# A four-layer graph network: the eight-head scores as extra columns of a projection, a matrix turned by block loads, and a new order of the tail work

### Which function is being tuned?

```python
def layer0(x, adj, w_self, w_neigh):
    s = where(adj.sum(1) > 0, adj @ x[:, 0], 0)
    return relu(x @ w_self.T + s[:, None] * w_neigh.sum(1)[None, :])
def layer1(x, adj, W, a):                       # 4 heads of 128
    h = heads(x @ W)
    e = leaky(h @ a1 [i] + h @ a2 [j])          # 0.2 below zero
    return elu(softmax(mask(e, adj)) @ h)
def layer2(h, adj, W_lin, attn_w):              # 8 heads of 64
    g = (h @ W_lin.T).reshape(n, 8, 64)
    e = leaky(einsum('nhd,d->nh', g, a_l)[i] + einsum('nhd,d->nh', g, a_r)[j])
    return softmax_over_j(mask(e, adj)) @ g
def layer3(x, adj, W_self, b_self, W_nb, b_nb, W_comb, b_comb):
    agg = mask @ x / maximum(deg, 1)
    return relu(concat([x @ W_self + b_self, agg @ W_nb + b_nb]) @ W_comb + b_comb)
x = layernorm(x + layer(x))                     # after each of the four
```

### What was edited?

1. Projection 2's matrix has 16 more columns, W_lin turned times the attention vector, so its product gives the scores. It is done in two banks of 272 and 256 columns, and VectorE copies scores and halves out of the banks. ScalarE has no part in it.
2. W_lin is no longer turned by TensorE and stored in layer 0. Sixteen loads bring it in blocks of 32, VectorE turns it within the blocks during chunk 1 of the attention, and makes the score columns during chunk 2.
3. The bias product and the head means: VectorE first adds up the four scaled rows per partition, and TensorE then does one matmul with ones for each bank in place of four. The bias product comes ahead of the last two fold products.
4. The stores of the folded matrices are waited for in later blocks.
5. In the z stage VectorE does one tail tile per z tile, and the turned tile's store is issued before the four loads of the next.
6. In layer 0 the products for the attention columns stand after `project0(1)`, and ScalarE's last square root is placed later.

```diff
+    def sum_bias(self, dve):
+        nc, terms = self.nc, self.bias_terms
+        dve.wait_ge(self.comb_in, 16 * K)
+        dve.wait_ge(self.bias_in, 32)
+        nc.vector.tensor_scalar(terms, self.comb[:, 0, :], self.bcol[:, 0:1], None, ALU.mult).then_inc(self.bias_summed, 1)
+        for c in range(1, K):
+            dve.wait_ge(self.bias_summed, c)
+            nc.vector.scalar_tensor_tensor(out=terms, in0=self.comb[:, c, :], scalar=self.bcol[:, c:c + 1], in1=terms,
+                                           op0=ALU.mult, op1=ALU.add).then_inc(self.bias_summed, 1)
+
     def bias_product(self, pe):
-        pe.wait_ge(self.bias_in, 32)
-        pe.wait_ge(self.fold_read, K - 1)
-        for c in range(K):
-            last = self.nc.tensor.matmul(self.banks[K % 2][:], self.bcol[:, c:c + 1].to_broadcast([P, P]), self.comb[:, c, :],
-                                         start=(c == 0), stop=(c == K - 1))
-        last.then_inc(self.bias_done, 1)
+        pe.wait_ge(self.bias_summed, K)
+        self.nc.tensor.matmul(self.bias_bank[:], self.ones[:], self.bias_terms, start=True,
+                              stop=True).then_inc(self.bias_done, 1)
...
             F.product(pe, 1)
             F1.tensor(pe, p_rho)
+            F.bias_product(pe)
             F.product(pe, 2)
             F.product(pe, 3)
-            F.bias_product(pe)
-            turn_w2()
-            pe.wait_ge(xsum_ready, 1)
+            pe.wait_ge(mean_summed, K)
             for half, bank in enumerate((p_h, p_h2)):
-                for k in range(K):
-                    last = nc.tensor.matmul(bank[:, 0:D // 2], xsum[:, k:k + 1].to_broadcast([P, P]), w1[half][:, k, :],
-                                            start=(k == 0), stop=(k == K - 1))
+                lo = half * (D // 2 + 2 * H)
+                last = nc.tensor.matmul(bank[:, 0:D // 2], ones[:], mean_terms[:, lo:lo + D // 2], start=True, stop=True)
             last.then_inc(hmean_done, 1)
...
+            F1.vector_arguments(dve)
+            F.sum_bias(dve)
+            dve.wait_ge(xsum_ready, 1)
+            nc.vector.tensor_scalar(mean_terms, w1x[:, 0, :], xsum[:, 0:1], None, ALU.mult).then_inc(mean_summed, 1)
+            for k in range(1, K):
+                dve.wait_ge(mean_summed, k)
+                nc.vector.scalar_tensor_tensor(out=mean_terms, in0=w1x[:, k, :], scalar=xsum[:, k:k + 1], in1=mean_terms,
+                                               op0=ALU.mult, op1=ALU.add).then_inc(mean_summed, 1)
+            F1.vector_rows(dve, p_rho, rho_rows)
...
     def sync_consts(self, sp):
-        sp.dma_start(self.w2[:], self.w2t).then_inc(self.consts_in, 16)
+        for k in range(K):
+            for r in range(4):
+                sp.dma_start(self.turning[k][32 * r:32 * r + 32, :].rearrange("p (c a) -> p c a", a=32),
+                             self.w_blocks[k, r]).then_inc(self.w2_in, 16)
         sp.dma_start(self.avec[:], self.attn_w.partition_broadcast(P)).then_inc(self.consts_in, 16)
+
+    def vector_matrix(self, dve, k):
+        dve.wait_ge(self.w2_in, 64 * K)
+        for i, lo, wide in self.halves:
+            self.nc.vector.transpose(self.w2[:, k, lo:lo + D // 2],
+                                     self.turning[k][:, i * D // 2:(i + 1) * D // 2]).then_inc(self.w2_ready, 1)
+
+    def vector_columns(self, dve, k):
+        nc, d, prod = self.nc, self.d, self.prod
+        dve.wait_ge(self.consts_in, 16)
+        dve.wait_ge(self.w2_ready, 2 * k + 2)
+        if k > 0:
+            dve.wait_ge(self.w2a_ready, k)
+        for a in range(2):
+            for i, lo, wide in self.halves:
+                at = a * D + i * D // 2
+                nc.vector.tensor_tensor(prod[:, at:at + D // 2].rearrange("p (h d) -> p h d", d=d),
+                                        self.w2[:, k, lo:lo + D // 2].rearrange("p (h d) -> p h d", d=d),
+                                        self.avec[:, a * d:(a + 1) * d].unsqueeze(1).to_broadcast([P, 4, d]),
+                                        ALU.mult).then_inc(self.prod_ready, 1)
+        dve.wait_ge(self.prod_ready, 4 * k + 4)
+        nc.vector.reduce_sum(self.w2[:, k, D // 2:D // 2 + 16], prod[:].rearrange("p (h d) -> p h d", d=d),
+                             AX.X).then_inc(self.w2a_ready, 1)
...
     def tensor(self, pe):
         nc, p_h, xT = self.nc, self.p_h, self.xT
-        pe.wait_ge(self.consts_in, 32)
+        pe.wait_ge(self.w2_ready, 2 * K)
+        pe.wait_ge(self.w2a_ready, K)
         for t in range(T):
             pe.wait_ge(self.xT_ready, t + 1)
-            if t >= 4:
-                pe.wait_ge(self.h_ready, t - 3)
-            for k in range(K):
-                last = nc.tensor.matmul(p_h[t % 4][:], xT[t % 2][:, k, :], self.w2[:, k, :], start=(k == 0), stop=(k == K - 1))
-            last.then_inc(self.h_done, 1)
-
-    def scalar(self, act, att):
-        nc, h, d, layer1 = self.nc, self.h, self.d, self.layer1
-        for t in range(T + 1):
-            n = AT1[-1] + t // 4
-            if n < T and t % 4 == 0:
-                layer1.scalar_rows(act, att, NCH - 1, n)
-            if t > 0:
-                act.wait_ge(self.h_done, t)
-                nc.scalar.copy(h[:, t - 1, :, 0:d],
-                               self.p_h[(t - 1) % 4][:].rearrange("p (h d) -> p h d", d=d)).then_inc(self.h_ready, 1)
-            if n < T and t % 4 == 1:
-                layer1.scalar_elu(act, n)
-            if n < T and t % 4 == 3:
-                layer1.scalar_norm(act, n)
+            if t >= 2:
+                pe.wait_ge(self.h_ready, 2 * t - 2)
+            for i, lo, wide in self.halves:
+                for k in range(K):
+                    last = nc.tensor.matmul(p_h[2 * (t % 2) + i][:, 0:wide], xT[t % 2][:, k, :], self.w2[:, k, lo:lo + wide],
+                                            start=(k == 0), stop=(k == K - 1))
+                last.then_inc(self.h_done, 1)
 
     def vector(self, dve, att):
-        nc, H, d, h, prod = self.nc, self.H, self.d, self.h, self.prod
+        nc, H, d, h = self.nc, self.H, self.d, self.h
         nc.vector.memset(h[:, :, :, d:d + 1], 1.0)
 
-        def head_scores(t):
-            dve.wait_ge(self.h_ready, t + 1)
-            for k in range(2):
-                nc.vector.tensor_tensor(prod[:, k * D:(k + 1) * D].rearrange("p (h d) -> p h d", d=d), h[:, t, :, 0:d],
-                                        self.avec[:, k * d:(k + 1) * d].unsqueeze(1).to_broadcast([P, H, d]),
-                                        ALU.mult).then_inc(self.prod_ready, 1)
-            dve.wait_ge(self.prod_ready, 2 * t + 2)
-            nc.vector.reduce_sum(self.scores[:, t, 0:2 * H], prod[:].rearrange("p (h d) -> p h d", d=d),
-                                 AX.X).then_inc(self.score_done, 1)
-            dve.wait_ge(self.score_done, t + 1)
+        def copy_h(t):
+            dve.wait_ge(self.h_done, 2 * t + 1)
+            nc.vector.tensor_copy(self.scores[:, t, 0:2 * H],
+                                  self.p_h[2 * (t % 2)][:, D // 2:D // 2 + 2 * H]).then_inc(self.score_done, 1)
+            for i in range(2):
+                dve.wait_ge(self.h_done, 2 * t + 1 + i)
+                nc.vector.tensor_copy(h[:, t, 4 * i:4 * i + 4, 0:d],
+                                      self.p_h[2 * (t % 2) + i][:, 0:D // 2].rearrange("p (h d) -> p h d", d=d)
+                                      ).then_inc(self.h_ready, 1)
 
         def body(t, b):
             dve.wait_ge(self.x_in[b], 32 * (t - b) + 64)
             if warm(t):
-                dve.wait_ge(self.h_done, t - 1)
+                dve.wait_ge(self.h_done, 2 * t - 2)
             nc.vector.transpose(self.xT[b][:].rearrange("p k c -> p (k c)"), self.xin[b][:]).then_inc(self.xT_ready, 1)
-            if warm(t):
-                head_scores(t - 2)
+            if t > 0:
+                copy_h(t - 1)
             if t == 0:
                 self.layer1.vector_denominators(dve, att, NCH - 1, AT1[-1], SIZE1[-1])
-            n = AT1[-1] + (t - 1) // 4
-            if t > 0 and n < T:
-                if t % 4 == 1:
+            n = AT1[-1] + t // 5
+            if n < T:
+                if t % 5 == 1:
                     self.layer1.vector_mean(dve, n)
-                elif t % 4 == 2:
+                elif t % 5 == 2:
                     self.layer1.vector_sum(dve, n)
-                elif t % 4 == 3:
+                elif t % 5 == 3:
                     self.layer1.vector_elu(dve, n)
...
+                        if c == 1 and j == 20:
+                            P2.vector_matrix(dve, head)
+                        if c == 2 and j == 20:
+                            P2.vector_columns(dve, head)
...
+            def store_xT(t):
+                sp.wait_ge(xT_ready, t + 1)
+                sp.dma_start(scr["x3T"][t], xT[t % 2]).then_inc(xT_out[t % 2], 16)
+
             for t in range(2):
                 load_blocks(sp, xin[t], x3_blocks[t], z_in[t])
+            for t in range(2):
```

(126 more changed lines are left out.)

27 lines of the change are left out of this document (12 added, 15 removed).

### What did one profiled run look like?

How to read it: one execution, slowest core, us unless ns; L and a number is a source line. 1 busy time by engine, 2 the same in 40 slices (tenths; PEclk the granted TensorE clock), 3 DMA queues, 4 the chain that set the end, 5 groups by cost and what they waited for, 6 DMA issues and landing times.

```text
span 2369.0 us, 42178 instructions
## 1 busy us (share of the span) xinstructions
PE 2306.8 (97%) x17985; PEld 1460.2 (62%) x17985; DVE 1808.0 (76%) x2229; ACT 771.7 (33%) x1879; POOL 180.9 (8%) x219
## 2 busy tenths in 40 slices
PE   8998999999999999899999999999999899999998
PEld 6665799999999993333333333333333344687786
DVE  6998488989899988699999999999999732122323
ACT  5676501222222333203333311333422201233333
POOL 0001000000000000000000000222210210000000
PEclk9999999999999999999999999999999999999999
DMA  9999310110101125403444444466554882111221
GB/s 272 339 328 289 101 33 22 34 38 31 41 28 38 46 54 92 120 16 81 95 94 95 94 90 112 95 145 141 121 126 79 222 221 77 48 54 54 85 76 62
DMA packets 261838, 248.12 MB, mean 105 GB/s; under 512 B 194144, under 2 KB 196632, under 8 KB 261267
## 3 DMA queue, kind: packets, MB, share of 16 engines
q1 hardware_dynamic: 221155, 151.31, 23.0%
q0 software_dynamic: 14672, 68.17, 13.6%
q10 hardware_dynamic: 25824, 25.96, 3.5%
HBM read 135.06 MB, written 48.13 MB: 77 GB/s over the span
## 4 chain that ended last, share of the span: by engine, by line
PE 40%; DVE 9%; DMA 4%; issue 2%; ACT 1%; SPq 0%; POOL 0%; DVEq 0%; POOLq 0%; ACTq 0%; PEldq 0%
PE a_acc L1479 22%; PE a_acc L1518 9%; DVE a_wgt L1371 6%; PE a_acc L1505 4%; DMA a_w_nb<-a_wgt 3%; PE a_pz L1518 3%; PE a_pz L1492 2%; ACT a_wgt L1598 1%; DVE a_turned L1351 1%; PE a_acc L1473 0%; DMA x3T<-a_rho_b 0%; DVE a_st L1404 0%; DVE a_wgt L1401 0%; DMA l_zres<-z 0%; SPq L92 0%
## 5 line engine op out<-in xcount | busy, mean ns | idle before, releaser
L1479 PE MATMUL a_acc<-a_wgt,hbuf 128*32 128x416 f32 x9384 | 831.5, 513 | 9.8 <-DVE a_wgt L1371 8.4
L1479 PEld LDWEIGHTS a_acc<-a_wgt,hbuf 128*32 128x32 f32 x9384 | 299.2, 110 | 539.4 <-issue 454.4
L1123 PE MATMUL a_acc<-hbuf,a_wgt 128*128 128x129 f32 x5408 | 604.2, 275 | 2.0 <-DVE a_wgt L1090 2.0
L1123 PEld LDWEIGHTS a_acc<-hbuf,a_wgt 128*128 128x128 f32 x5408 | 604.0, 192 | 2.4 <-DVE a_wgt L1090 2.4
L1090 DVE SCALAR_TENSOR_TENSOR a_wgt<-shared,f_factors,adjT 128x512 f32<-128x512 f32 (+1 forms) x728 | 504.9, 710 | 59.0 <-PE a_acc L1123 4.8
L1371 DVE SCALAR_TENSOR_TENSOR a_wgt<-shared,f_factors,adjT 128x1664 f32<-128x1664 f32 x208 | 393.6, 1941 | 18.5 <-ACT a_wgt L1598 7.5
L1371 DVE SCALAR_TENSOR_TENSOR a_wgt<-a_rho_b,f_factors,adjT 128x1664 f32<-128x1664 f32 x208 | 391.9, 1940 | 10.9 <-ACT a_wgt L1598 4.1
L1518 PE MATMUL a_acc<-l_parts,l_cols 128*128 128x512 f32 x1040 | 255.1, 394 | 4.6 <-DVE shared L1433 1.7
L1518 PEld LDWEIGHTS a_acc<-l_parts,l_cols 128*128 128x128 f32 x1040 | 194.4, 188 | 53.6 <-issue 4.1
L1598 ACT ACTIVATE a_wgt<-a_wgt,f_factors 128x1664 f32<-128x1664 f32 x60 | 101.1, 1685 | 332.7 <-DVE a_wgt L1371 178.5
L1685 ACT CAST l_cols<-adjT 128x512 fp32r<-128x512 uint8 (+1 forms) x208 | 112.2, 541 | 205.7 <-PE a_acc L1518 107.0
(11 more groups left out here) (200 smaller groups left out, 1718.9 us busy)
## 6 DMA issues: line engine op xcount, KB each, us to landing
a_w_nb<-a_wgt POOLq DMA_DIRECT2D x60, 832.0 KB, 6.7
shared<-in_adj_dram SPq DMA_DIRECT2D x25, 556.0 KB
l_rest<-in_adj_dram SPq DMA_DIRECT2D x25, 556.0 KB
l_rest<-in_adj_dram SPq DMA_DIRECT2D x25, 551.5 KB
x<-l_x POOLq DMA_DIRECT2D x26, 256.0 KB, 5.3
a_xin<-x ACTq DMA_DIRECT2D x26, 256.0 KB, 2.7
x<-a_xin ACTq DMA_DIRECT2D x26, 256.0 KB, 2.0
p_xin<-x SPq DMA_DIRECT2D x104, 64.0 KB, 2.5
```

The costliest lines, as they stand in the source:

```text
L1123: last = nc.tensor.matmul(bank[m][:, (i - i0) * (d + 1):(i - i0 + 1) * (d + 1)], wgt[n % W][:, i * P:(i + 1) * P], h[:, j, head, :], start ...
L1479: last = nc.tensor.matmul(acc[u % 2][k][32 * g:32 * g + 32, :].rearrange("p (t c) -> p t c", c=32), weights[k], streams[:, :, 32 * g:32 * ...
```

### How fast was the old version?

| what | value |
|---|---|
| median of 3 | 2368.72 us (2368.27 to 2370.46) |
| the profiled execution's own time | 2370.78 us |
| its span | 2369.0 us |
| granted TensorE clock, share of full | 0.994 |
| TensorE matmuls busy | 2306.8 us (97%) |
| VectorE busy | 1808.0 us (76%) |
| ScalarE busy | 771.7 us (33%) |
| GpSimd busy | 180.9 us (8%) |

### Faster or slower?

Change in run time: -1.1%.

| | before | changed |
|---|---|---|
| median of 4 | 2369.59 us (2368.27 to 2373.19) | 2344.48 us (2342.77 to 2346.53) |
| span of the profiled execution | 2369.0 us | 2341.0 us |

The ratio of the changed kernel to the one before is 0.9892 (95% interval 0.9875 to 0.9909): 25.1 us less, by the medians. The forecast was 2349 us.

A forecast was written before the change was run, and what follows sets the result against it. TensorE was taken to bound the kernel wherever the change acts, so only relieving it or shortening its waits counts. The terms 7 + 4 + 2 - 1 + 8 = 20 us gave 2349 us, range 2341 to 2358.

The forecast's parts named there:

- The end of layer 0: Between layer 0's loop and attention 1: bias product, head means and turning of W_lin take less of TensorE; 7 us gained.
- The end of the second block: End of attention 1's block: bias product ahead of two products, 3 us, and shorter way to the scores, 1 us.
- Projection 2: Second projection: 16 more columns cost some 2 us, 4.6 us of idle time mostly goes; net 2 us gained.
- The matrix work between attention weights: Attention 1: making the matrix and score columns on VectorE may starve TensorE; 1 us lost.
- The z stage: First ten of 26 z tiles come near 3.45 us instead of 4.7; 12.4 us at most, 8 counted.
- The rival of the forecast: z stage: loads behind the store land too late, all 26 tiles at 4.7 us; 2377 us, chance of slower 0.03.

### Why was the prediction right in direction and near in size, and where its sum was wrong?

The forecast was 20 us less, 2349 us, in a range of 2341 to 2358; measured were 25.1 us less, 2344.5 us. The largest single cause of the gain was one that it left out. That the total came near is in part luck: by the stages of the two profiled executions, 28.0 us apart, the places that the forecast counted gave 16.4 us (7.4 + 4.0 + 3.9 - 4.8 + 5.9) and not 20, the loop of layer 0 gave 14.6, and attention 2 and layer 3 took 3.0 more.

**The main cause: the layer-0 loop, not counted.** The change also moved two small things there: the 2-column products for the attention columns went behind the projection of tile 1, and ScalarE's last square root behind the turning of tile 24. The forecast gave them no term. With these two edits alone, the kernel before took 2357.3 us instead of 2368.6, 11.3 of the 25.1 us, and the loop ended at 236.3 us instead of 247.0; in the full change it ended at 232.4. Before, the products (4.65 us) stood ahead of tile 1's projection, which then took 6.12 us, at a granted clock of 0.60, for matmuls that take 3.7 elsewhere; VectorE waited 5.32 us for it, and held the row buffer. From 36.2 to 40 us the transfers fell to 69 GB/s. From 40 us on they run at 334 GB/s and TensorE is busy nearly all the time, so the gap isn't won back. With the products alone put back, the changed kernel took 2351.0 us, and that wait was 5.31 us again. The square root waited for the last rows, while ScalarE could have turned tile 24: with it alone put back, the kernel took 2348.3 us, and tiles 23 to 25 took 16.7 us from start to start instead of 11.4.

**The end of layer 0: right.** Bias product, head means and the turning of W_lin were to leave TensorE for about 7 us. The stretch from the loop's end to the attention went from 28.7 to 21.3 us, 7.4 us. The sums on VectorE did run beside the fold products. TensorE's rows explain it: 2.6 us each for the bias product and the means, and 2.5 for the turning with its idle time. The later waits for the stores of the folded matrices had no term, and no run tests them alone.

**The end of the second block: right.** Forecast 4 us, measured 26.7 to 22.7: the bias product went from 3.6 to 1.0 us, and TensorE's wait ahead of attention 2 from 5.4 to 4.2.

**Projection 2: right in sign, half in size.** Forecast 2 us net, measured 3.9. Both prices were too small. The 16 columns were to cost 2 us; a tile takes 3.56 us from start to start instead of 3.43, which is 3.4 us over 26 tiles. The waits were counted as 4.6 us, and 4.7 us of waits inside the stage did go. What the forecast left out is what stands behind them in the kernel before:

```profile
903.58 7.47 PE L966 MATMUL p_ph<-p_w,p_xT 128*128 128x512 f32 x16 [1.68 <-DVE p_xT L1003]
...
921.11 7.11 PE L966 MATMUL p_ph<-p_w,p_xT 128*128 128x512 f32 x12 [2.85 <-DVE p_xT L1003]
```

The tile behind the 2.85 us wait took 5.23 us instead of 3.43, at a granted clock of 0.71, and the tiles behind the shorter waits another 1 us together. That makes 7.5 us gained against 3.4 paid, 4 us net. The 0.453 us for a 512-column matmul already had this slow tile in it; undisturbed ones take 3.43/8 = 0.43 us.

**The matrix work between attention weights: too cheap.** It was priced at 1 us at most. Attention 1 grew by 4.8 us. The waits that ended with VectorE's weights:

```profile
PE a_acc L1157 <- DVE a_wgt L1118: 2.1, 4, 0.5
```

That is four waits of 0.53 us, each about 2 us behind the start of a reduction that makes score columns, 2.1 us in all. In each such call VectorE does four products of 0.41 us and a reduction of 1.22 us in a row, and TensorE's supply of weights runs out. 1.7 us more go with a lower clock at the start of the block: in the first 3 us of attention 1 the granted clock was 0.54 of full, so nearly all at the lower level, 1.2 GHz. TensorE had been idle for 2.07 us before it. That is no fixed price of the change: with the products or the square root put back the clock there was 1.00 after an idle time as long, and the stage took 608.5 us; with the old z stage put back it was 0.67, and the stage took 610.2. Why it differs stays open. About 1 us stays unexplained.

**The z stage: right for the first ten tiles, wrong for the other sixteen.** Forecast 8 us, measured 5.9; with the old z stage put back the kernel took 2353.8 us. The first ten tiles, which the forecast priced, took 38.5 us instead of 47.1, so its 8 us came. It took the other sixteen to stay as they were, and they took 57.6 us instead of 55.0. In all six traces the old order gives 46.4 to 47.8 and 55.0 to 55.8 us, the new one 38.5 to 39.6 and 56.2 to 57.6. TensorE's waits for the turned tile, first before, then changed (us in total, times, longest):

```profile
PE a_pz L1492 <- DVE a_rho_b L1381: 9.3, 7, 3.1
...
PE a_pz L1537 <- DVE a_rho_b L1425: 3.8, 4, 2.1
```

Of the 3.8 us that are left, 1.7 stand in the last sixteen tiles, where the kernel before had none. The store and the four loads of each tile are issued by one queue, and the chain now runs through them. The chain of waits of the changed kernel, in order of time (start us, us, what; SPq is an issue on SyncE):

```profile
1866.59 0.33 SPq L1335
...
1866.96 0.56 SPq L92
...
1867.56 0.94 SPq L92
1868.54 0.67 SPq L92
...
1869.26 0.64 SPq L92
...
1869.94 0.62 SPq L1335
...
1870.60 0.56 SPq L92
1871.20 1.15 SPq L92
...
1872.40 0.69 SPq L92
1873.13 4.30 DMA shared<-x
1877.46 0.71 DVE a_rho_b L1425
```

These five issues took 3.35 us (1866.59 to 1869.94), those of the next tile 3.88, and those of the tiles from 1854.9 us on 3.94 and 3.88, where TensorE needs 3.43 us for a tile. Then a load needs 4.3 us to land, and TensorE's next tile started at 1878.2 after 1.05 us of waiting. The Trainium skill, page "DMA: Bandwidth & Descriptors", section "Issuing engines are not separate DMA queues", says that starting transfers from several engines saves only the time on the sequencer, usually small beside the transfer. Here one 64 KB load took 0.6 to 1.2 us to issue and 4.3 to land, which agrees; but the five issues of a tile on one queue add up to as much as TensorE's tile or more. That a second queue would win the 2.6 us back is not tested.

The other 2.1 us of waiting come early: the first tail tile waited 4.4 us for a load of `hbuf` that stood behind sixteen of these loads, where the kernel before waited 2.0.

The rival of the forecast, that the store ahead of the loads would hold all tiles at 4.7 us each, didn't come: the stage took 96.2/26 = 3.7 us a tile.

### What carries over to other kernels?

In a loop whose transfers and TensorE are both busy nearly all the time, look at the first two or three turns: whatever holds a buffer there (here a 5.3 us wait of VectorE for a projection that stood behind work not needed yet) delays every later load, and small moves in program order can be worth more than removing work. In the last turns, look for an engine that stands in front of a late input while it has other work ready. When a diff has several items, give each a term in the sum, also those that look like tidying, and look at what the change does to the part of a stage that has no waits yet.

### What did the runs show of the hardware?

TensorE's granted clock fell behind 32 matmul instructions with 2 columns, although they kept the engine busy. Rows of the kernel before (the products, then the projection behind them) and of the changed kernel (the same two):

```profile
25.50:30.00 4.50, 4.50 (x32) 4.50 (x33) 4.32 (x10) 3.54 (x7) 0.72 (x1) 0.79 1.10 212
30.00:36.10 6.10, 6.10 (x11) 2.65 (x12) 0.78 (x5) 0.22 (x1) 0.00 (x0) 0.60 0.79 311
...
27.40:31.00 3.60, 3.60 (x35) 3.60 (x34) 3.29 (x9) 0.74 (x2) 0.10 (x1) 1.00 1.01 306
32.10:37.50 5.40, 5.34 (x10) 2.39 (x11) 4.96 (x12) 4.46 (x16) 0.55 (x1) 0.69 1.15 299
```

Before, the clock was 1.00 ahead of the products (23.0 to 25.5 us), 0.79 over them and 0.60 over the next 6.1 us, in which eight matmul instructions took 6.12 us instead of 3.70. TensorE had been idle for 0.68 us just ahead of them, but in the changed kernel it was busy without a pause from 23.9 us to the end of the products, and the projection behind them still ran at 0.69 and took 5.33 us. The Trainium skill, page "TensorE: Matmul & The Clock Gate", Part 1, says that the throttled state, half of 2.4 GHz, is the default and that activity releases it. A granted clock of 0.60 agrees with this, as most of the stretch was at the lower level. But idle time doesn't explain the fall in the changed kernel.

- The clock also fell behind waits: to 0.69 behind 5.43 us of idle time ahead of tile 24, and to 0.71 behind 2.85 us in projection 2. Behind 2.07 us ahead of attention 1 it fell in two kernels (0.54 and 0.67) and stayed at 1.00 in two others with the same instructions there. Where it fell, the matmuls behind the wait took some 1.7 us longer.
- A transposition of 32x32 blocks of 256 columns took 0.41 to 0.42 us on VectorE, and the same of 512 columns 0.70.
- Three kernels with the same instructions up to tile 23 of the loop reached it at 217.6, 218.1 and 220.2 us, with the transfers at 325 GB/s or more: in such a loop a difference of 2 to 3 us between two traces is no sign of an effect of the code.
